# Destination logits of a graph attention kernel: one matmul of 24 columns a tile in place of three of 8

## The diff under test

- Logits: the three parts stand beside each other, 24 columns a tile, written by one matmul; PSUM then holds 16 x 3 x 8 = 384 columns a macro in place of 128. VectorE sums the three parts by a `reduce_sum` into SBUF ahead of the addition of the source's logit.
- The weights of the edge attributes (`webd`) get the same shape, with zeros in parts 1 and 2, so the edge matmul of a half macro has 192 columns in place of 64.
- The turned rows of layer 2 (`psO`) move from bank 0 to bank 2. TensorE turns them later (after the fourth group of feed-forward products), ScalarE copies them after the one-hot of the macro after next, and the logits no longer wait for that copy.

```diff
-            m["webd"] = sb_early("webd", [P, 2, G // 2, H])
+            m["webd"] = sb_early("webd", [P, 2, G // 2, 3, H])
...
+                own(pool.memset(m["webd"][:, :, :, :, :], 0.0))
...
-    psA = psum[:, 0, 0:G * H]
-    psO = psum[:, 0, P:3 * P]
+    psA = psum[:, 0, 0:3 * G * H].rearrange("p (t q h) -> p t q h", q=3, h=H)
...
+    psO = psum[:, 2, P:3 * P]
...
                     gelu_part(2)
-                    if turning is not None:
-                        front_turned(turning)
                     if M + 2 < MACROS:
                         node_onehot(M + 2, lambda: gelu_part(3))
                     else:
                         gelu_part(3)
+                    if turning is not None:
+                        front_turned(turning)
...
                     for half in range(2):
+                        t0 = half * G // 2
                         if has_ea:
-                            c = half * G // 2 * H
-                            X.matmul(psA[:, c:c + G // 2 * H], ea[:, b, half, :],
-                                     m["webd"][:, l, :, :].rearrange("p t h -> p (t h)"), start=True, stop=False)
-                        for t in range(half * G // 2, (half + 1) * G // 2):
-                            for q in range(3):
-                                last = X.matmul(psA[:, t * H:(t + 1) * H], onehot_t[:, b, t, :],
-                                                a3[:, bass.ds(w[t // J], 1), q, :].rearrange("p o h -> p (o h)"),
-                                                start=not has_ea and q == 0,
-                                                stop=q == 2 and (not has_ea or (t + 1) % (G // 2) == 0))
+                            X.matmul(psA[:, t0:t0 + G // 2, :, :].rearrange("p t q h -> p (t q h)"), ea[:, b, half, :],
+                                     m["webd"][:, l, :, :, :].rearrange("p t q h -> p (t q h)"), start=True, stop=False)
+                        for t in range(t0, t0 + G // 2):
+                            last = X.matmul(psA[:, t, :, :].rearrange("p q h -> p (q h)"), onehot_t[:, b, t, :],
+                                            a3[:, bass.ds(w[t // J], 1), :, :].rearrange("p o q h -> p (o q h)"),
+                                            start=not has_ea, stop=not has_ea or (t + 1) % (G // 2) == 0)
                     last.then_inc(pre_ready, 1)
...
                         move_ends(M + 1)
-                    if turning is not None:
-                        front_turn(turning)
                     products(1)
...
                     products(3)
+                    if turning is not None:
+                        front_turn(turning)
                     to(8)
...
                     if ahead:
-                        if turning is not None:
-                            pe.wait_ge(o_t_ready, turning + 1)
                         logits(M + 2, w)
...
                     dve.wait_ge(pre_ready, M + 1)
+                    n = ch.inc(V.reduce_sum(alpha[:, :].rearrange("p (t h) -> p t h", h=H),
+                                            psA.rearrange("p t q h -> p t h q"), axis=AX.X))
                     dve.wait_ge(gathered[k], 16 * G * (M // SLOTS + 1))
+                    ch.wait(dve, n)
                     a_src = gbuf[:, k, :, 0:ROW].rearrange("p t (h x) -> p t h x", x=HX)[:, :, :, C]
                     n = ch.inc(V.tensor_tensor(alpha[:, :].rearrange("p (t h) -> p t h", h=H),
-                                               psA.rearrange("p (t h) -> p t h", h=H), a_src, ALU.add))
+                                               alpha[:, :].rearrange("p (t h) -> p t h", h=H), a_src, ALU.add))
```

More of the change, by code:

```diff
@@ L440, in _ @@
                     then(V.reduce_sum(we[:, l, :], prod[:, l, :].rearrange("p (h c) -> p h c", c=C), axis=AX.X))
-                    then(V.tensor_tensor(m["webd"][:, l, :, :], mask[:, :, :],
+                    then(V.tensor_tensor(m["webd"][:, l, :, 0, :], mask[:, :, :],
                                          we[:, l, :].unsqueeze(1).to_broadcast([P, G // 2, H]), ALU.mult))
```

## The program it belongs to

```python
alpha = a_src[src] + a_dst[dst] + a_edge        # layers 0 and 1
e     = leaky_relu(a_src[src] + a_dst[dst])     # layer 2, with self loops
```

## Where the time went without the edit

| what | value |
|---|---|
| median of 3 runs | 6559.24 us (6556.0 to 6568.89) |
| profiled execution: time, span | 6564.14 us, 6562.4 us |
| busy PE, PEld | 5057.9 us (77%), 3770.5 us (57%) |
| busy DVE, ACT, POOL | 4365.7 us (67%), 4205.7 us (64%), 4770.6 us (73%) |
| mean granted clock of PE | 0.845 |
| DVE waits for the gather before L1325, whole span | 757.0 us, 188 waits |
| ACT waits for the turned rows (L1166) before L1008, whole span | 93.5 us, 30 waits, longest 4.8 us |
| POOL waits at the layer changes (POOLq L104) | 97.1 us, 3 waits |

### One profiled run, no edit

One profiled execution on the slowest core, in us unless ns is written; L12 is line 12 of the kernel. 1 busy time (PEld: TensorE's weight loads), 2 busy tenths in 40 slices (PEclk: granted clock), 3 DMA queues, 4 the chain that ended last, 5 costly groups with the idle time before them and its releaser, 6 DMA issues. The chain is left out here.

```text
span 6562.4 us, 133100 instructions
## 1 busy us (share of the span) xinstructions
PE 5057.9 (77%) x31591; PEld 3770.5 (57%) x31591; DVE 4365.7 (67%) x11869; ACT 4205.7 (64%) x8284; POOL 4770.6 (73%) x5044
## 2 busy tenths in 40 slices
PE   6677777777777577888888787867888888888887
PEld 5555555555555455555555555545666666666666
DVE  5666666666666566666676676656777767777775
ACT  4555555555555466666666666655777777777776
POOL 4777777777777577777777777757777777777773
PEclk8888888888888788888888888878899988898989
DMA  8655555555555455555555555545555555555553
GB/s 201 163 149 148 151 148 148 148 151 148 149 147 148 119 149 158 156 158 161 156 154 158 157 157 160 158 125 144 147 148 150 150 149 149 146 148 148 145 151 91
DMA packets 512560, 982.67 MB, mean 150 GB/s; under 512 B 131270, under 2 KB 311279, under 8 KB 511834
## 3 DMA queue, kind: packets, MB, share of 16 engines
q0 software_dynamic: 240816, 677.43, 38.5%
q1 hardware_dynamic: 271018, 296.73, 15.1%
HBM read 926.49 MB, written 47.15 MB: 148 GB/s over the span
## 5 line engine op out<-in xcount | busy, mean ns | idle before, releaser
L874 POOL DMA_INDIRECT gbuf_e<-htab,src_t x4992 | 4741.7, 950 | 1655.4 <-issue 1509.7
L1115 PE MATMUL psum<-gbuf_e,onehot_e 128*128 128x264 f32 (+1 forms) x9984 | 3096.7, 457 | 24.3 <-DVE gbuf_e L1300 22.5
L1115 PEld LDWEIGHTS psum<-gbuf_e,onehot_e 128*128 128x128 f32 x9984 | 2159.7, 225 | 478.6 <-issue 27.7
L1300 DVE TENSOR_TENSOR gbuf_e<-gbuf_e,psum 128x1024 f32<-128x1024 f32 x1248 | 1494.0, 1215 | 208.2 <-ACT psum L914 191.2
L889 ACT ACTIVATE onehot_e<-iota,nd_t 128x128 f32<-128x128 f32 x4992 | 1500.4, 388 | 40.3 <-PE psum L1115 39.5
L1311 DVE TENSOR_TENSOR acc<-acc,psum 128x264 f32 (+1 forms) x2496 | 1062.6, 426 | 604.1 <-PE psum L1115 541.0
L1121 PE MATMUL psum<-ident,alpha_e 128*128 128x128 f32 x312 | 129.3, 414 | 1008.6 <-DVE alpha_e L1330 1005.8
L1102 PE MATMUL psum<-a_dst,onehot_t_e 128*128 x14976 | 788.5, 170 | 117.7 <-ACT onehot_t_e L908 56.5
L1102 PEld LDWEIGHTS psum<-a_dst,onehot_t_e 128*128 128x128 bf16 x14976 | 696.8, 99 | 245.2 <-issue 140.0
L914 ACT ACTIVATE psum<-dif_e 128x128 f32<-128x128 f32 x312 | 87.1, 279 | 1165.6 <-DVE dif_e L1375 1136.6
L904 ACT ACTIVATE onehot_t_e<-dl_e,pidx 128x2048 bf16<-128x2048 bf16 x312 | 621.5, 1992 | 255.8 <-DMA dl_e<-nd_dram 255.8
(11 more groups left out here) (255 smaller groups left out, 4783.0 us busy)
## 6 DMA issues: line engine op xcount, KB each, us to landing
dl_e<-nd_dram SPq DMA_DIRECT2D x312, 512.0 KB
gbuf_e<-htab,src_t POOLq DMA_INDIRECT x4992
ea_e<-in_ea_b SPq DMA_DIRECT2D x1664, 16.0 KB
link_e<-link_dram SPq DMA_DIRECT2D x312, 64.5 KB
htab<-row_e SPq DMA_DIRECT2D x98, 132.0 KB
link_dram<-link SPq DMA_DIRECT2D x13, 516.0 KB, 7.5
htab<-acc SPq DMA_DIRECT2D x25, 264.0 KB
own_row_e<-htab SPq DMA_DIRECT2D x49, 132.0 KB
```

Of the source, the lines that this page charges most:

```text
L874: pool.indirect_dma_start(out=gbuf[:, M % SLOTS, t, 0:ROW], out_offset=None, in_=d["htab"][l], in_offset=bass.IndirectOffsetOnAxis(ap=m["s ...
L1115: last = X.matmul(psM[:, step % banks, 0:W], onehot[:, M % 2, t + j, :], gbuf[:, M % SLOTS, t + j, :], start=j == 0, stop=j == J - 1)
L1300: V.tensor_tensor(rows, rows, exP[:, t, :].unsqueeze(3).to_broadcast([P, 4, H, C]), ALU.mult).then_inc(weighted, 1)
```

## Timing with the edit

Change in run time: +1.2%.

The changed kernel took 6642.05 us as the median of 4 runs (6635.85 to 6645.95), against 6559.63 us before (4 runs, 6556.0 to 6568.89): a ratio of 1.0122, 95% interval 1.0106 to 1.0138. It is 82 us slower. The profiled execution after has a span of 6640.7 us, 78.3 us over the 6562.4 us of before.

A forecast was written before the change was run, and what follows sets the result against it. The prediction took the gather to bound the kernel almost throughout, with 30 to 35 us of gaps for a faster TensorE to give back; it took 24 of them as won: 6559 - 24 = 6535 us, range 6517 to 6560.

The forecast's parts named there:

- in layers 0 and 1 it falls into VectorE's waits for the gather: Layers 0 and 1: VectorE's sum of 384 PSUM columns, about 0.46 us a macro, falls into its waits for the gather.
- the strongest way to a loss: Layer 2: the sum lengthens the chain by 0.46 us in half of 104 macros, TensorE's saving not on it: 6583 us.
- TensorE's saving: Layer 2: 32 of 48 small matmuls a macro go, the run falling from 3.30 to about 1.1 us.
- the pause of 0.30 us: GpSimd in layer 2: ordinary issue pause; 30 of them lie in its 27.7 us of waits for sums, leaving 19 us excess.
- the gather's issue entry: GpSimd in layer 2: 432.4 us over 1382 issues, of which about 11 us lie over the ordinary pause.
- TensorE to be free 2.2 us sooner: Layer 2: with 16 matmuls in place of 48 a macro, TensorE finishes the logits 2.2 us sooner.
- part of the gain would be hidden: Layer 2: the sums wait meanwhile for VectorE's weighting, which itself waited 2.44 us for the exponentials.
- ScalarE's 93.5 us of waits: ScalarE's wait for the turned rows, ahead of one-hot and exponentials; most should go with the turn moved behind.
- the gather is the floor: GpSimd: 4992 indirect transfers at 1.25 us fill 6251 us of the 6562.4 us span, 20.0 us a macro.
- 30 to 35 us above that floor: Gaps where the gather waits for TensorE: layer 2's 19 and 11 us plus a few in layers 0 and 1; 24 taken as won.

The follow-up runs named there:

- The sum of 256 columns: Kernel before with two logit parts, one 16-column matmul a tile, turn in its old place, VectorE summing both parts: 6598.01 us, ratio 1.0062.

## Review

### Why the prediction was wrong

**The main cause is the sum of the three parts on VectorE, in layer 2.** Put alone into the kernel of before, it took 6610.85 us against 6561.19 us, 50 us; taken out of the changed kernel, it gave 57 us back (6642.05 to 6585.23 us). One of them takes 0.55 us, and 104 macros x 0.55 us are 57 us: in layer 2 nearly all of it lies on the path. What is left of the 82 us, 24 us, came with the rest of the change, as is told below. In layers 0 and 1 it is hidden, as was forecast: the gathers issued there in the same time are the same within two.

**The step that failed: "in layers 0 and 1 it falls into VectorE's waits for the gather", with nothing charged for layer 2.** The forecast priced the instruction nearly right (0.46 us against 0.55 us) and then did not put it into the sum, though it named it as the strongest way to a loss, for half the macros and 24 us. Its sum was 6559 - 24 us: the -24 stood for TensorE's saving together with the moved turn, and the change without the sum of parts measured +24 us; the sum of parts stood at 0, and measured 57. What decided was in the trace of before: VectorE waited 757.0 us for the gather ahead of the addition over the whole span, but in layer 2 only 41.5 us, in 17 of 88 macros, between 4500 and 6300 us:

```profile
DVE alpha_e L1325 <- DMA gbuf_e<-htab,src_t: 41.5, 17, 6.0
...
L1325 DVE TENSOR_TENSOR alpha_e<-psum,gbuf_e 128x128 f32<-128x128 f32 x88 | 31.7, 360 | 42.4 <-DMA gbuf_e<-htab,src_t 41.5
```

In the other 71 there was no idle time at that place for a longer VectorE to fall into. Layer 1 lacked it in many macros too, but had 162.6 us of it in 57 waits (2300 to 4380 us), about 1.6 us a macro of its some 100 against 0.5 in layer 2, and lost nothing. VectorE was busy 72% of the 1800 us of layer 2, and still on the chain, because its idle time stands elsewhere: it waits for ScalarE's exponentials (119.6 us) and for TensorE's row sums (195.6 us), each of which waits for VectorE in turn. (One step of the working is loose: with the pause of 0.30 us that the forecast names, the gather's issue entry holds 18 us over the ordinary pauses, not 11; 11 go by 0.305 us. Nothing of the outcome hangs on it.)

**The saving on TensorE was real and not on the path.** The forecast took TensorE to be free 2.2 us sooner in a macro of layer 2. In the macro that was looked at, the logits fell from 3.30 to 1.10 us (in others from 2.17 to 0.55 us, as at 5073.92 us before and 5077.58 us after), but the row sums behind them started only 0.31 us earlier after the logits' start, because they wait for the weighting, and that for the exponentials, whose time the change does not move. The forecast said that part of the gain would be hidden; in that macro nearly all of it was. Over the whole kernel the row sums' wait for VectorE's weighting rose from 22.5 to 427.6 us.

**The rest of the change cost 24 us, which was not foreseen, and work given back to TensorE undid it.** Without the sum the changed kernel still took 6585.23 us, 24 us over the kernel of before. When 32 matmuls a macro whose result nobody reads were added in layer 2, it took 6560.93 us: so these 24 us come with the work taken off TensorE, at least where the turn is moved and the logits are 24 columns wide. That they come through its clock fits, but was not shown by itself. Without the added matmuls TensorE idled 173 us ahead of the row sums in 1800 us of layer 2, the mean granted clock there was 0.88 and a row sum's matmul took 451 ns; with them 15 us, 0.89 and 441 ns. The size is enough, by an estimate from the rows: in that stretch the row sums are 2800 matmuls, 10 ns each, and the feed-forward products 640 at 11 ns and 640 at 3 ns (414 and 411 ns), 37 us in 87 macros, so about 44 us in 104, of which 24 us arrived.

Two runs speak against a simpler reading. With two parts of 16 columns, the turn in its old place and no sum, TensorE idled 152.7 us at the same place, but the clock was 0.89, a row sum's matmul took 446 ns and the loss was 6 us: the idle time ahead of the row sums is not by itself the price. With the sum alone added to the kernel of before, TensorE waited there for 0.3 us, and clock and row sums were 0.88 and 450 ns all the same: the lower clock also comes with a slower macro, so a part of it may be an effect and not a cause. By the Trainium skill, "TensorE: Matmul & The Clock Gate", section "What's actually happening", the clock is set by how busy TensorE has lately been, and throttled is its default. The traces agree in part: with the added matmuls it was 0.89 in place of 0.88, but in layer 1 the change took TensorE's busy time from 1646.68 to 1476.29 us of 2080 and the mean clock rose from 0.84 to 0.86.

**The wait for the turned rows was no gain.** The forecast expected most of ScalarE's 93.5 us of waits for them to go when the turn was moved. They rose to 182.9 us. The kernel of before with the move alone took 6558.66 us, ratio 0.9998 (0.9988 to 1.0008). In 1800 us of layer 2 this wait rose by 49 us and the next one, for VectorE's differences, fell by 30: most of it is the same idle time under another name.

**What the forecast had right:** the gather is the floor, at 1.25 us a tile, and layers 0 and 1 do not move. But 30 to 35 us above that floor were taken as TensorE's to give back, and no run with less work on TensorE gave any of them back. As the waits read, they belong to a chain through VectorE, ScalarE and TensorE in turns, which the change made longer.

**What stays open.** Shorter logits with the turn in its old place, two parts of 16 columns and no sum, cost 6 us (6565.12 us, ratio 1.001, 1.0 to 1.002), and with the moved turn and 24 columns 24 us. Whether the moved turn or the width makes the difference was not separated, and with it how the 24 us come about. The sum of 256 columns cost 33 us where all of it on the path would be 44; the runs do not tell why a quarter of it is hidden. Three parts with the turn in its old place and bank were not tried: 384 columns of logits and 256 of turned rows are more than the 512 columns that the kernel's PSUM tensor has in a bank.

### What to carry to other kernels

Before work is moved from one engine to another, look in the stage that matters for the wait into which it is to fall: an instruction is free only where the receiving engine idles long and often enough at that very place, and 757 us of such waits over the whole span said nothing of layer 2, which held 41.5 us of them in 1800. Where a macro passes in turns through several engines, an engine that is busy 72% can have nearly all of an added instruction on the path, and a saving ahead of a wait that another engine ends is turned into more waiting. An idle time whose releaser is named is not yet a gain: ask what the engine would wait for next.

### What the runs showed of the hardware

The same matmuls run at two speeds within layer 2. In a macro after the change TensorE waited 1.85 us ahead of the row sums, and the next 3.00 us ran at a granted clock of 0.50, the 1.2 GHz level; 11 us later the same matmuls ran at 1.00, the 2.4 GHz level. Stretch, its length, PE busy, clock, DMA share, GB/s, after the change:

```profile
5036.50:5039.50 3.00, 3.00 (x7) 0.50 0.83 268
5047.80:5049.60 1.80, 1.80 (x9) 1.00 0.37 110
```

Eight of them took 3.97 us at the lower level and 2.00 us at the higher (at 5036.48 and at 5047.71 us). This is not new with the change: in the same macro before it, the row sums also started at 0.50 (3.56 us for eight), though TensorE had just worked for 3.30 us on logits. What changed over the layer is how often: in the 1800 us of layer 2 21% of the row sums' matmuls took over 600 ns after the change, 18% before it, 20% without the sum of parts and 16% with the added matmuls (counted in the traces). In the changed kernel without the sum, 32 matmuls a macro whose result nobody reads repaid 24 us of 6585: more work on TensorE made the kernel faster.
